# Memory attention on one core: every step of units, half blocks and blocks ordered by a table of due times

## What was changed

`order()` no longer nests loops. It yields a fixed start and then all steps sorted by a due time counted in units: a unit's step is due at n plus its entry of `BY_UNIT`, a block's at 6a plus that of `BY_BLOCK`, a half block's at 6a plus its entry of `BY_HALF`. Two steps that shared a name with another engine's work get names, and places, of their own: ScalarE's exponential of the lowered top scores ("raise", before in "top") and GpSimd's three parts ("shift", before in "base"; "pick", before in "exp"; "keep", before in "rcopy"). The instructions themselves, their buffers and their waits are the same.

```diff
+BY_UNIT = {"score": -0.72, "scopy": 0.28, "top": 0.35, "raise": 0.73, "total": 1.06, "shift": 1.1, "spare": 1.15, "base": 1.24, "log": 1.37,
+           "exp": 1.81, "pick": 1.84, "turn": 2.24, "recall": 2.48, "tcopy": 2.66, "keep": 3.26, "rcopy": 3.44}
+BY_BLOCK = {"xturn": -6.55, "norm": -5.97, "xcopy": -5.58, "square": -3.38, "qsum": -3.29, "scale": -3.24, "qmul": -2.95, "out": 12.87, "y": 13.36,
+            "ynorm": 14.18, "store": 14.94}
+BY_HALF = {"query": (-5.73, -4.32), "qadd": (-4.82, -3.76), "qturn": (-2.92, -2.5), "qcopy": (-2.77, -0.96), "pair": (8.87, 9.44),
+           "sm": (9.08, 9.87), "mix": (9.94, 10.54), "den": (10.58, 12.5), "oT": (11.01, 13.02)}
...
-        for n in range(UNITS + 5):
-            if n % chunks == 0 and n // chunks + 1 < NSEQ:
-                ahead = front(n // chunks + 1)
...
+        first = [(key, 0) for key in ("norm", "xturn", "xcopy", "query")] + [("keys", j) for j in range(4)]
+        yield from first + [("qadd", 0), ("query", 1), ("qadd", 1), ("square", 0), ("qsum", 0), ("scale", 0), ("qmul", 0), ("qturn", 0), ("qcopy", 0), ("qturn", 1), ("qcopy", 1),
+                            ("norm", 1), ("score", 0), ("scopy", 0), ("score", 1), ("res", 0), ("bres", 0)] + [("vals", j) for j in range(4)]
+        due = [(n + at, key, n) for key, at in BY_UNIT.items() for n in range(UNITS)]
+        due += [(chunks * a + at, key, a) for key, at in BY_BLOCK.items() for a in range(NSEQ)]
+        due += [(chunks * a + at, key, 2 * a + half) for key, both in BY_HALF.items() for a in range(NSEQ) for half, at in enumerate(both)]
...
+        yield from (step for step in as_due(due) if step not in done)
...
-        elif what == "top":
+        elif what == "raise":
             act.wait_ge(*lowered.at(n))
...
-        elif what == "base":
+        elif what == "shift":
             pool.wait_ge(*spared.at(n))
...
-        elif what == "exp":
+        elif what == "pick":
             pool.wait_ge(*exped.at(n))
...
-        elif what == "rcopy" and not value(n):
+        elif what == "keep" and not value(n):
```

More of the change, by code:

```diff
@@ L2426, in order @@
     def order():
[L2427 to L2434, removed]
         yield "begin", 0
@@ L2493, in order @@
-        yield from behind
+        first = [(key, 0) for key in ("norm", "xturn", "xcopy", "query")] + [("keys", j) for j in range(4)]
+        yield from first + [("qadd", 0), ("query", 1), ("qadd", 1), ("square", 0), ("qsum", 0), ("scale", 0), ("qmul", 0), ("qturn", 0), ("qcopy", 0), ("qturn", 1), ("qcopy", 1),
+                            ("norm", 1), ("score", 0), ("scopy", 0), ("score", 1), ("res", 0), ("bres", 0)] + [("vals", j) for j in range(4)]
+        due = [(n + at, key, n) for key, at in BY_UNIT.items() for n in range(UNITS)]
@@ new lines, in order @@
+        due += [(chunks * a + at, key, a) for key, at in BY_BLOCK.items() for a in range(NSEQ)]
+        due += [(chunks * a + at, key, 2 * a + half) for key, both in BY_HALF.items() for a in range(NSEQ) for half, at in enumerate(both)]
+        done = set(first) | {("score", 0), ("scopy", 0), ("score", 1), ("norm", 1)} | {(key, n) for key in ("query", "qadd", "qturn", "qcopy") for n in range(2)} | \
+            {(key, 0) for key in ("square", "qsum", "scale", "qmul")}
+        yield from (step for step in as_due(due) if step not in done)
```

## The program it belongs to

```python
q = _ln((x @ Wq.T + bq).reshape(-1, 48, 16), gq, bq_ln)       # 48 slots of 16
scores = einsum('bnd,nkd->bnk', q, key / norm(key))           # 64 keys a slot
sc = softmax(scores where among the slot's top 8, else -1e6)
out = einsum('bnk,nkd->bnd', sc, value) + q @ Wres.T + bres
out = out @ Wmem.T + bmem                                     # 48 heads of 64: 16 k, 16 v, 16 q
hk, hq = elu(k) + 1, elu(q) + 1
# causal linear attention: sum over s <= t of (hq_t . hk_s) v_s
lo = scale * that / (sum(cumsum(hk) * hq) + EPS)
x = x + _ln(h + lo @ Wo.T, g_out, b_out)                      # h = layernorm(x)
```

## The kernel as it stood

| | |
|---|---|
| time, median of 3 | 4291.81 us (4291.29 to 4294.32) |
| profiled execution, its own time | 4291.41 us |
| its span | 4290.1 us |
| PE busy in the span | 3237.2 us (75%) |
| DVE busy in the span | 2423.4 us (56%) |
| ACT busy in the span | 1654.5 us (39%) |
| POOL busy in the span | 1408.1 us (33%) |
| last `y` of the stage starts | 766.2 us |

### Its profile

The page is one execution under the profiler, slowest core; times in us unless marked ns, Lnnn a source line. Parts: engine busy times, 40 slices in busy tenths (PEclk is TensorE's granted clock), DMA queues, the critical chain, the costliest instruction groups (busy, mean ns, idle before and its releaser), DMA issues. The chain is left out here.

```text
span 4290.1 us, 53020 instructions
## 1 busy us (share of the span) xinstructions
PE 3237.2 (75%) x17693; PEld 2077.1 (48%) x17693; DVE 2423.4 (56%) x6479; ACT 1654.5 (39%) x3713; POOL 1408.1 (33%) x1086
## 2 busy tenths in 40 slices
PE   5888888767952667776688888757869857767898
PEld 3666666545631232332465666534656622325655
DVE  6787875355334888888232332344552258884543
ACT  3656565111212455454233333323712234445521
POOL 3666665102443454445121121220002035540110
PEclk7888888888986888889899999968969978899999
DMA  3000000301442000000000000011021110000000
GB/s 92 5 9 6 9 6 8 131 17 45 127 121 81 0 1 0 0 0 0 15 8 1 1 1 1 8 31 81 2 99 40 43 42 1 0 8 21 2 1 20
DMA packets 71034, 116.12 MB, mean 27 GB/s; under 512 B 28689, under 2 KB 58537, under 8 KB 68018
## 3 DMA queue, kind: packets, MB, share of 16 engines
q1 hardware_dynamic: 61170, 86.50, 6.0%
q0 software_dynamic: 9600, 26.23, 2.4%
HBM read 88.58 MB, written 24.12 MB: 26 GB/s over the span
## 5 line engine op out<-in xcount | busy, mean ns | idle before, releaser
L1244 POOL TENSOR_TENSOR L_attn_state<-L_attn_state,L_attn_ccol 128x1024 f32<-128x1024 f32 x192 | 453.1, 2360 | 528.4 <-DVE L_attn_state L1237 527.1
L1237 DVE TENSOR_TENSOR_SCAN L_attn_state<-L_attn_decay,bank 128x1024 f32<-128x1024 f32 x192 | 438.4, 2283 | 41.2 <-ACT L_attn_decay L1214 16.0
L1203 PE MATMUL bank<-L_attn_state,ident 128*128 128x512 f32 x768 | 420.9, 678 | 22.7 <-POOL L_attn_state L1244 22.7
L1197 PE MATMUL bank<-L_attn_parts,L_attn_select 96*128 96x512 bf16 x384 | 138.6, 443 | 255.7 <-DVE bank L1229 240.9
L1123 POOL TENSOR_TENSOR L_xattn_prob<-L_xattn_prob,L_xattn_inv 128x1024 f32<-128x1024 f32 x64 | 121.2, 1895 | 567.2 <-DVE L_xattn_inv L1106 567.2
L1214 ACT ACTIVATE L_attn_decay<-L_attn_dt,L_attn_A 128x512 f32<-128x512 f32 x384 | 256.1, 716 | 130.8 <-DVE L_attn_state L1237 116.5
L1229 DVE TENSOR_TENSOR bank<-L_attn_dtx,bank 128x1024 f32<-128x1024 f32 x192 | 236.0, 1229 | 59.1 <-PE bank L1197 52.9
L1203 PEld LDWEIGHTS bank<-L_attn_state,ident 128*128 128x128 f32 x768 | 164.6, 217 | 187.9 <-issue 129.5
L1197 PEld LDWEIGHTS bank<-L_attn_parts,L_attn_select 96*128 96x128 bf16 x384 | 30.0, 102 | 391.7 <-DVE bank L1229 339.9
L1047 ACT ACTIVATE L_xattn_prob<-L_xattn_masked,L_xattn_low 128x256 f32<-128x256 f32 x256 | 126.9, 497 | 209.2 <-DVE L_xattn_low L1101 127.3
L1219 ACT COPY L_attn_ccol<-bank 128x512 f32<-128x512 f32 x192 | 111.8, 582 | 235.0 <-PE bank L1197 140.5
(11 more groups left out here) (603 smaller groups left out, 7608.7 us busy)
## 6 DMA issues: line engine op xcount, KB each, us to landing
L_ffn_ew<-in_L_ffn_experts SPq DMA_DIRECT2D x4, 3072.0 KB, 21.0
L_ffn_made<-L_ffn_yout SPq DMA_DIRECT2D x24, 512.0 KB, 3.0
L_ffn_w<-in_L_ffn_w SPq DMA_DIRECT2D x4, 2048.0 KB, 13.8
L_xattn_ctx<-in_ctx_rows SPq DMA_DIRECT2D x3, 2048.0 KB, 8.4
L_ffn_rows<-L_ffn_xh SPq DMA_DIRECT2D x8, 512.0 KB, 2.9
L_ffn_made<-L_ffn_yout SPq DMA_DIRECT2D x12, 256.0 KB, 2.1
L_attn_rows<-in_x SPq DMA_DIRECT2D x16, 128.0 KB, 5.6
turned<-L_attn_rows SPq DMA_DIRECT2D x16, 128.0 KB, 2.3
```

Of the source, the lines that this page charges most:

```text
L1197: pe.matmul(self.spread.bank(2 * N + i)[:, :], self.select[:, NSTATE * i + n, :], parts[:, :], start=True, stop=True).then_inc(*self.sprea ...
L1203: t = pe.matmul(self.y[unit % len(self.y)][m][:, :], self.c.ident[:, :], self.state[N % 3][:, m, :], start=n == 0, stop=n == 15)
L1237: dve.tensor_tensor_scan(flat(self.state[N % 3]), flat(self.decay[N % 2]), flat(self.drive), 0.0, ALU.mult, ALU.add).then_inc(*self.scanne ...
L1244: pool.tensor_tensor(state[:, :, :], state[:, :, :], self.ccol[N % 2][:, :].unsqueeze(1).broadcast_to([P, 2, GT]), ALU.mult).then_inc(*sel ...
```

## On the chip

New time over old: 0.9778, so faster.

The kernel after takes 4195.71 us (median, 4194.61 to 4199.76) against 4291.55 us of before on the same chip: ratio 0.9778, 95% interval 0.9761 to 0.9794, or 95.8 us less.

A forecast was written before the change was run, and what follows sets the result against it. The prediction took TensorE to bound the memory attention, idle mainly in two waits. Sum: 4292 - 57 (waits regained) + 10 (recall) - 10 (clock) = 4235 us, range 4178 to 4288 us.

The forecast's parts named there:

- TensorE bounds, through these two waits: Memory attention: TensorE bounds; query turning waits for VectorE's scaling, pairs for GpSimd's features, 5.3 us a block, about 85 us over 16.
- Two thirds of the wait comes back, 57 us: Memory attention: spreading query steps and moving the pair later returns about two thirds of TensorE's 85 us idle time, 57 us.
- Recall behind its own unit's turning costs 0.1 us a unit, 10 us: Recall has little but 0.95 us of score matmuls to hide the bank copy: 0.1 us a unit, 10 us over 96.
- The better clock gives 10 us: Memory attention: the stretch with fewer gaps had the better granted clock, 0.90 against 0.81; 10 us gain added for that.
- The rival, 1.3 us lost in every unit on recall: Recall waits for ScalarE's late copy: 125 us lost over 96 units, about 4332 us; chance of slower by over 0.2% 0.13.

## Review

### Why the prediction was right, and where its terms were off

The forecast of faster and its range, 4178 to 4288 us, held; the likeliest time, 4235 us, was 39 us too high. The main cause of the 95.8 us gained: TensorE's two long waits in each block, of about 3.2 us for the scaled queries and 2.0 us for the kept features, are gone but for one in the last block, and with them the fall of the granted clock to one half that came with the first. With the old order kept and the waits filled with dummy matmuls the clock of 100 to 650 us rose from 0.86 to 0.99 and the kernel took 4259.6 us, so about 33 us are the clock's (against 4293.0 us of before beside that run); the other 64 us, down to 4195.7 us, come with the new places of the steps, which take the waits away. With the query steps alone put close together again in the new order, the kernel took 4327.0 us and lost all of the gain. The figures below are of the stretch from 100 to 650 us, where the kernel before gets through 77 units of eight slots, six to a block, and the kernel after through 88.

- **TensorE bounds, through these two waits (right).** The two waits were 68.7 us (27.5 + 41.2) in 77 units, 5.4 us a block, and are 6.5 us (5.0 + 1.5) in 88 units, 0.4 us a block. That TensorE bounds the new order as well is not shown: from 100 to 625 us VectorE is busy for 474.79 us there and TensorE for 468.21.
- **Two thirds of the wait comes back, 57 us (too low).** Nearly all of these waits went, 5.4 - 0.4 = 5.0 us a block or about 79 us over 16 blocks. I had allowed for a third of it to stay.
- **Recall behind its own unit's turning costs 0.1 us a unit, 10 us (mis-sized).** It waits 44.0 us (29.4 + 14.6) in 88 units, 0.5 us a unit or 48 us over 96. All idle time before matmuls is therefore only from 5.4 down to 4.4 us a block (64.9 us in 88 units). The term counted on two score matmuls of 475 ns, 0.95 us, to hide the copy of the probabilities; a unit has four, which take 0.70 us together at the full clock in the kernel before. The price of these waits in time is not settled: with recall alone due later the kernel took 4375.6 us, and with recall and the attention behind it later 4292.8 us, as other waits came back.
- **The better clock gives 10 us (mis-sized, the largest miss in TensorE's own time).** TensorE's busy time fell from 37.5 to 33.1 us a block (485.01 us in 88 units), 4.4 us or 70 us over 16 blocks; of this the clock alone brought 33 us into the time in the old order. One block of the kernel before shows why: from a wait of 3.2 us on the clock stood at 0.50 for 13.7 us, and four matmuls of recall took 1.22 us instead of 0.71. The two windows of 50 us that the forecast compared, at 0.81 and 0.90, were mixtures of 0.50 and 1.00: about 19 us of the first and 10 us of the second stood at 0.50. Their difference could not give the price of the slow clock, as both had it. The Trainium skill, page "TensorE: Matmul & The Clock Gate", section "Part 1: The HAM clock gate (the "warmup" mystery)", says that the gate knows two states, 1.2 and 2.4 GHz, and is set by how busy TensorE has lately been; this case's trace agrees, with 0.50 and 1.00 in its short windows.
- **Why 70 us less of busy time and 15 us less of idle time are not the two causes.** The dummy matmuls gave the old order 4.1 us a block of faster work, but dummies and waits together came to 7.9 us a block, 2.5 us more than the waits before. The new order has 4.4 us a block of waits in their place, about 3.5 us less, which over 16 blocks is over 50 of the 64 us between these two kernels. It spends this time in short pieces: from 100 to 625 us none is longer than 1.2 us, and the clock stays at 1.00.
- **The rival, 1.3 us lost in every unit on recall (did not come).** Its mechanism is there, recall waiting for the copied probabilities, but at 0.5 us a unit; the longest such wait is 1.6 us, in the last block.

### What to carry to other kernels

A long wait of TensorE can cost, beside itself, slow matmuls behind it: look at the granted clock in windows of 1 or 2 us around the longest waits, not in stretches that average over them. Many short waits can be cheaper than a long one in each block with nearly the same sum (here 4.4 us a block at a clock of 0.99 against 5.4 us at 0.86), so spread a chain that crosses engines until no single wait is long. To tell the clock from the wait, fill the wait with dummy matmuls into a bank that the real work then overwrites; what remains of the gain is the order's.

### What was not expected of the hardware

- The clock did not fall in the kernel after from 100 to 625 us although TensorE was idle nearly as long as before: 56.8 us of idle time ahead of its matmuls in these 525 us, in pieces of up to 1.2 us. In the last block longer waits come back, 1.6 us before 632.5 us and 3.2 us before 646.4 us, and behind each the clock falls to 0.50:

```profile
100.00:625.00 525.00, 468.21 (x3892) 354.30 (x3890) 474.79 (x2571) 371.52 (x769) 392.98 (x325) 1.00 0.03 8
...
630.00:635.00 5.00, 3.13 (x21) 2.54 (x21) 0.82 (x2) 3.23 (x5) 3.28 (x3) 0.89 0.00 0
635.00:640.00 5.00, 5.00 (x22) 4.18 (x20) 0.12 (x1) 1.60 (x3) 1.26 (x1) 0.77 0.00 0
640.00:645.00 5.00, 2.40 (x18) 1.67 (x16) 1.32 (x4) 2.19 (x4) 0.74 (x2) 1.00 0.00 0
645.00:650.00 5.00, 2.08 (x24) 1.92 (x26) 1.29 (x2) 0.00 (x0) 3.40 (x4) 0.75 0.03 6
```

- A short operation of VectorE with two inputs in SBUF, started while an operation of GpSimd runs, can last until GpSimd's ends. In the timeline of the kernel after:

```profile
321.18 1.11 DVE L2753 MAX8 L_attn_top<-L_attn_t 128x8 f32<-128x64 f32 x8
...
321.83 1.90 POOL L2814 TENSOR_TENSOR L_attn_t<-L_attn_t,L_attn_base 128x1024 f32<-128x1024 f32 x1
...
322.40 1.41 DVE L2758 TENSOR_TENSOR L_attn_low<-L_attn_top 128x64 f32<-128x64 f32 x1
```

The subtraction of the top scores (L2758) ends at 323.81 us, 0.08 us after GpSimd's shift at 323.73. In the kernel before, from 100 to 650 us, the subtraction started beside an operation of GpSimd in 76 of 77 units and ended about 0.08 us after it each time; the other one took 225 ns. Its mean rose from 791 to 1153 ns between the kernels, while that of the base's addition, 149 ns at the shortest, fell from 774 to 236 ns. The Trainium skill, page "GPSIMD Engine Reference", section "1. Specifications", says that GpSimd's SBUF interfaces are shared with VectorE and contend with VectorE's instructions of two SBUF inputs; the trace agrees.
